# A message layer whose node update moves into its edge pass, in a four-layer graph network on one Trainium2 core

### What is the reference?

```python
def _L1_gnn_ref(node_states, edge_index, edge_rel_emb, W1, b1, W2, b2, Wn, bn, gamma, beta):
    src, dst = (edge_index[0], edge_index[1])
    m_input = jnp.concatenate([node_states[src], node_states[dst], edge_rel_emb], axis=-1)
    h = jax.nn.relu(m_input @ W1 + b1)
    messages = jax.nn.relu(h @ W2 + b2)
    agg = jax.ops.segment_sum(messages, dst, num_segments=node_states.shape[0])
    updated = node_states + jax.nn.relu(agg @ Wn + bn)
    return _layer_norm(updated, gamma, beta)
...
x = _layernorm(x + _L1_gnn_ref(x, edge_index, edge_attr_64, L1_gnn_W1, ...), axis=-1)
# third layer, first lines: k, q, v of every node by its type, then per edge
k = typed_linear(x, ntype, Wk).reshape(N, H, Dh)
q = typed_linear(x, ntype, Wq).reshape(N, H, Dh)
v = typed_linear(x, ntype, Wv).reshape(N, H, Dh)
```

### What was edited?

`message_nodes` is dissolved into `messages`. A node block of 640 may start once the group `READY[g]` has been added; its work is cut into 13 parts, and `turns` gives one part to each turn of the edge loop, five turns behind that group. The fifth block starts after the last group. A flag computed in the first stage (`wide[3]`) chooses between this form and a slower one for other graphs. One-hot (64 columns for the whole group, instead of 32 for each tile) and edge features (64 columns) share the tile `mixed`; it is turned by four products instead of three, one copy takes it to `rhs`, and one product of 512 columns replaces the window's product and the four of the edge features. Sums of a group come as one window of 64 nodes, added once instead of four times. Loops over groups are written out, gather indices are read in place, and the rings of gathered rows and of edge features hold six groups instead of four. GpSimd no longer has a part in the node update. The core of the diff, of the code that is added:

```diff
+READY = [E // N * GN * (g + 1) // GE + 1 for g in range(NG - 1)] + [Q - 1]
...
                     dve.wait_ge(reached, 1)
+                    for g in range(NG - 1):
+                        dve.tensor_scalar(late[:, g:g + 1], rows[0:1, 0, READY[g] + 1:READY[g] + 2], float(GN * (g + 1)), float(GE), ALU.is_lt, ALU.mult).then_inc(reached, 1)
+                    dve.tensor_copy(late[:, NG - 1:NG], reach[:, 1:2]).then_inc(reached, 1)
...
+    def as_spread(eng, program):
+
+        reach = nc.values_load(wide[0:1, 3:4], engines=[eng.engine], min_val=0, max_val=GE,
+                               skip_runtime_bounds_check_because="every node has an edge of its own")
+        with eng.If(reach < REACH):
+            program(1, True)
+        with eng.Else():
+            program(GE // REACH, False)
 
...
+            gathered = tmp("gathered", [P, GS, J, D])
+            mixed = tmp("mixed", [P, HS, J, REACH + REL])
...
+            lhs, rhs = tmp("lhs", [P, WS, D]), tmp("rhs", [P, 2, GE])
...
+            def turns(early):
+
+                steps, at = {}, -1
+                for g in range(NG):
+                    at = max(READY[g] + 5 if early and g < NG - 1 else Q + 4, at + 1)
+                    for part in range(KN + 8):
+                        steps[at + part] = (g, part)
+                    at += KN + 7
...
+            def pool_program(pool):
+                for q in range(Q):
+                    hold(pool, h_mm, q - GS + 1)
+                    pool.nop(nofuse=True)
+                    for j in range(J):
+                        pool.indirect_dma_start(gathered[:, q % GS, j, :], None, msg_table,
+                                                bass.IndirectOffsetOnAxis(ap=src_idx[:, q * J + j:q * J + j + 1], axis=0)).then_inc(src_in[q % GS], 16)
...
+                    for w in range(nw):
+                        at = nw * q + w
+                        hold(sp, sides_mm, at - WS + 1)
+                        sp.dma_start(lhs[0:REACH, at % WS, :], msg_window[bass.ds(base + w * REACH, REACH), :]).then_inc(win_in[at % WS], 16)
...
+                    if part == KN + 7:
+                        late[t + 5] = g
+                    if t in late:
+                        store(late.pop(t))
...
+                def sides(q):
...
+                        for j in range(J):
+                            if w == 0:
+                                mm = pe.transpose(ps_t[:, j, :], mixed[:, s, j, :], ident[:, :])
...
+                def first_layer(q, w):
...
+                    pe.matmul(ps_h[q % 2][:, :, :], lhs[0:k, at % WS, :], rhs[0:k, at % 2, :], start=(w == 0), stop=False, skip_group_check=True).then_inc(sides_mm, 1)
...
+                def own(q):
+                    pe.wait_ge(src_in[q % GS], 16 * J * (q // GS + 1))
+                    for j in range(J):
+                        mm = pe.matmul(ps_h[q % 2][:, j, :], gathered[:, q % GS, j, :], ident[:, :], start=False, stop=True, skip_group_check=True)
...
+                def collect(q):
...
+                            picked = mixed[:, q % HS, j, 0:REACH] if w == 0 else hot[:, w - 1, j, :]
+                            mm = pe.matmul(ps_a[:, :], message[:, q % 2, j, :], picked, start=(j == 0), stop=(j == J - 1))
...
+                def update(g, half):
+                    pe.wait_ge(added, nw * (min(READY[g], Q - 1) + 1))
+                    hold(pe, n_out, 2 * g + half)
+                    for k in range(K4 * half, KN if half else K4):
+                        mm = pe.matmul(ps_n[:, k % K4, :], of_nodes(agg1, g, k), wn[:, :], start=True, stop=True)
...
+                for t, g, part in turns(early):
+                    if nw == 1:
+                        if 0 <= t - 1 < Q:
+                            first_layer(t - 1, 0)
+                            own(t - 1)
+                        if t < Q:
+                            sides(t)
+                        if 0 <= t - 2 < Q:
+                            send(t - 2)
+                        if 0 <= t - 3 < Q:
+                            collect(t - 3)
...
+                    if g is None:
+                        continue
+                    if part < 2:
+                        update(g, part)
+                    if 6 <= part < KN + 6:
+                        turn(KN * g + part - 6)
+                    if 7 <= part < KN + 7:
+                        project(KN * g + part - 7)
...
+                def mark(q):
...
+                    dve.tensor_tensor(mixed[:, q % HS, :, 0:REACH], steps_down[:, 0:REACH].unsqueeze(1).to_broadcast([P, J, REACH]), near, ALU.is_equal).then_inc(marked, 1)
...
+                def add(q):
...
+                        hold(dve, added, at)
+                        dve.tensor_tensor(agg1[:, to], agg1[:, to], ps_a[:, :], ALU.add).then_inc(added, 1)
...
+                for t, g, part in turns(early):
+                    if nw == 1:
+                        if t + 2 < Q:
+                            mark(t + 2)
+                        if 0 <= t - 4 < Q:
+                            add(t - 4)
+                        if 0 <= t - 2 < Q:
+                            bias(t - 2)
...
+                    if g is None:
+                        continue
+                    if part < 2:
+                        update(g, part)
+                    if part == 3:
+                        norm(g)
+                    if part == 5:
```

More of the change, by code:

```diff
@@ L112, in build @@
     through = sb("through", [H, Q + 2])
[L113 removed]
+    wide = sb("wide", [1, 4], I32)
     lane = sb("lane", [P, P // WIN])
@@ L1257, in messages @@
[L1257 to L1263, removed]
@@ L1264, in messages @@
-            src_in, win_in, attr_in, marked, h_mm = (pair(n, S) for n in ("src_in", "win_in", "attr_in", "marked", "h_mm"))
-            staged = pair("staged")
-            h_out, m_mm, biased, m_out, a_mm = (pair(n) for n in ("h_out", "m_mm", "biased", "m_out", "a_mm"))
+            GS, WS, HS = 6, 4, 6
+            C = 3 * D
+            PASSES = GE // REACH
+            w2 = tmp("w2", [P, D])
+            b1, b2 = tmp("b1", [P, 1]), tmp("b2", [P, D])
+            gathered = tmp("gathered", [P, GS, J, D])
@@ new lines, in messages @@
+            mixed = tmp("mixed", [P, HS, J, REACH + REL])
+            hot, steps_down = tmp("hot", [P, PASSES - 1, J, REACH]), tmp("steps_down", [P, GE])
+            lhs, rhs = tmp("lhs", [P, WS, D]), tmp("rhs", [P, 2, GE])
+            hidden, shifted, message = (tmp(n, [P, 2, J, D]) for n in ("hidden", "shifted", "message"))
+            ps_t, ps_m, ps_a = psum("ps_t", [P, J, P]), psum("ps_m", [P, J, D]), psum("ps_a", [P, REACH])
+            ps_h = [psum(f"ps_h{s}", [P, J, D]) for s in range(2)]
@@ L1267, in messages @@
+            weights_in, win_in, attr_in, src_in = sem("weights_in"), pair("win_in", WS), pair("attr_in", HS), pair("src_in", GS)
+            cleared, tail_in, marked, turned, copied, sides_mm, h_mm, h_out, m_mm, biased, m_out, a_mm, added = (sem(n) for n in
+                ("cleared", "tail_in", "marked", "turned", "copied", "sides_mm", "h_mm", "h_out", "m_mm", "biased", "m_out", "a_mm", "added"))
             full = (E - (Q - 1) * GE) // P
             rest = E - (Q - 1) * GE - full * P
-            LOADS = Q // S
@@ L1271, in sync_program @@
[L1271 to L1347, removed]
@@ L1401, in messages @@
-            with nc.Block() as block:
-                @block.gpsimd
-                def _(pool):
-                    gathers(pool, idx, src_idx, staged, gathered, msg_table, src_in, [(h_mm, 1)])
-                @block.sync
-                def _(sp):
-                    both_ways(sp, lambda nw: sync_program(sp, nw))
-                @block.tensor
-                def _(pe):
-                    both_ways(pe, lambda nw: pe_program(pe, nw))
-                @block.scalar
-                def _(act):
-                    both_ways(act, lambda nw: act_program(act, nw))
-                @block.vector
-                def _(dve):
-                    both_ways(dve, lambda nw: dve_program(dve, nw))
@@ L1423, in message_nodes @@
-    def message_nodes(agg1):
-        with ExitStack() as ctx:
-            tmp, psum, sem, pair = scope(ctx, "n1")
-            C = 3 * D
             wn, bn, gamma, beta = tmp("wn", [P, D]), tmp("bn", [P, D]), tmp("gamma", [P, D]), tmp("beta", [P, D])
@@ L1433, in message_nodes @@
             types, mask = tmp("types", [P, NG, KN], I32), tmp("mask", [P, NT, NG * KN])
-            r1, y, z, v, kept, y2 = (tmp(n, [P, 2, KN, D]) for n in ("r1", "y", "z", "v", "kept", "y2"))
+            r1, y, z, v, y2 = (tmp(n, [P, 2, KN, D]) for n in ("r1", "y", "z", "v", "y2"))
             masked, xt = tmp("masked", [P, 2, KN, NT, D]), tmp("xt", [P, 2, NT, D])
-            rows = tmp("rows", [P, 2, KN, 2 * D])
-            q_rows = tmp("q_rows", [P, 2, KN, D])
+            rows, q_rows = tmp("rows", [P, 2, KN, 2 * D]), tmp("q_rows", [P, 2, KN, D])
             stats, mean_var = tmp("stats", [P, 2, KN, 6]), tmp("mean_var", [P, 2, KN, 2])
```

(256 more changed lines are left out.)

281 lines of the change are left out of this document (75 added, 206 removed).

### What does the profiler show before the change?

One profiled execution on the slowest core, in us unless ns is written; L12 is line 12 of the kernel. 1 busy time (PEld: TensorE's weight loads), 2 busy tenths in 40 slices (PEclk: granted clock), 3 DMA queues, 4 the chain that ended last, 5 costly groups with the idle time before them and its releaser, 6 DMA issues. The chain is left out here.

```text
span 3279.4 us, 47591 instructions
## 1 busy us (share of the span) xinstructions
PE 2154.2 (66%) x10935; PEld 1873.2 (57%) x10935; DVE 1683.5 (51%) x5452; ACT 945.0 (29%) x3043; POOL 2044.5 (62%) x1817
## 2 busy tenths in 40 slices
PE   5458888876859999995646666776535555555530
PEld 3357777765748888885435556666434444444430
DVE  3367777775123333334526666667664444444426
ACT  2356666652124444442200000000012222222210
POOL 3577776730017777772157777770548888888883
PEclk9655555555559999997765555555666666666655
DMA  5655544420513333331044444440035555555545
GB/s 212 234 147 146 144 137 135 138 78 17 193 49 91 89 90 90 90 92 37 37 130 133 131 133 137 135 134 12 12 81 80 80 78 79 79 79 79 79 52 180
DMA packets 322945, 340.02 MB, mean 104 GB/s; under 512 B 118323, under 2 KB 240880, under 8 KB 321466
## 3 DMA queue, kind: packets, MB, share of 16 engines
q0 software_dynamic: 113152, 163.68, 24.3%
q1 hardware_dynamic: 209626, 174.53, 17.8%
HBM read 264.10 MB, written 75.48 MB: 104 GB/s over the span
## 5 line engine op out<-in xcount | busy, mean ns | idle before, releaser
L2352 POOL DMA_INDIRECT side<-e_merged,e_row x416 | 649.4, 1561 | 142.7 <-issue 107.3
L655 POOL DMA_INDIRECT e_gathered<-rel_src_table,rel_idx x416 | 436.3, 1049 | 203.3 <-issue 121.2
L1696 POOL DMA_INDIRECT e_kv<-kv_table,e_idx x416 | 421.4, 1013 | 126.0 <-issue 124.9
L434 POOL DMA_INDIRECT e_gathered<-msg_src_table,e_idx x416 | 399.6, 961 | 125.7 <-issue 116.2
L1223 ACT COPY e_spread<-e_ps_t 32x128 f32<-32x128 f32 x832 | 212.0, 255 | 375.4 <-PE e_ps_t L2262 350.2
L2262 PE MATMUL e_ps_t<-ident,e_onehot 128*128 128x128 f32 x104 | 46.7, 451 | 389.9 <-DVE e_onehot L1215 389.9
L1743 PE MATMUL e_ps_q<-e_window,e_spread 64*128 64x128 f32 x832 | 214.6, 437 | 111.5 <-DMA e_window<-q_table 72.2
L712 PE MATMUL e_ps_a<-e_typed,e_rel 128*128 128x72 f32 x832 | 206.0, 429 | 98.9 <-DVE e_typed L836 98.9
L698 PE MATMUL e_ps_r<-e_window,e_spread 64*128 64x128 f32 x832 | 215.3, 437 | 67.0 <-DMA e_window<-rel_dst_table 37.9
L1743 PEld LDWEIGHTS e_ps_q<-e_window,e_spread 64*128 64x128 f32 x832 | 185.0, 325 | 127.2 <-DMA e_window<-q_table 93.8
L2262 PEld LDWEIGHTS e_ps_t<-ident,e_onehot 128*128 128x128 f32 x104 | 18.3, 176 | 416.9 <-DVE e_onehot L1215 416.9
(11 more groups left out here) (419 smaller groups left out, 4658.3 us busy)
## 6 DMA issues: line engine op xcount, KB each, us to landing
e_src_all<-src_padded SPq DMA_DIRECT2D x104, 256.0 KB
e_keys<-tile_keys SPq DMA_DIRECT2D x104, 128.0 KB
e_window<-rel_dst_table SPq DMA_DIRECT2D x416, 32.0 KB
e_offsets<-group_offsets SPq DMA_DIRECT2D x104, 128.0 KB
e_attr<-in_edge_attr_dram SPq DMA_DIRECT2D x103, 128.0 KB
rel_src_table<-t_up SPq DMA_DIRECT2D x5, 2560.0 KB
n_parts<-side SPq DMA_DIRECT2D x40, 320.0 KB
side<-n_zeros SPq DMA_DIRECT2D x48, 256.0 KB
```

Of the source, the lines that this page charges most:

```text
L434: pool.indirect_dma_start(to[:, u, j, :], None, table, bass.IndirectOffsetOnAxis(ap=numbers[:, half, u * J + j:u * J + j + 1], axis=0)).th ...
L655: pool.indirect_dma_start(gathered[:, q % GS, j, :], None, rel_table, bass.IndirectOffsetOnAxis(ap=rel_idx[:, q * J + j:q * J + j + 1], ax ...
L1696: pool.indirect_dma_start(kv[:, slot, j, :], None, kv_table, bass.IndirectOffsetOnAxis(ap=idx[:, half, k * J + j:k * J + j + 1], axis=0)). ...
L2352: pool.indirect_dma_start(side[copy], bass.IndirectOffsetOnAxis(ap=row[:, s4, j:j + 1], axis=0), merged[:, s4, j, :], None, compute_op=ALU ...
```

### What were the times without the change?

| what | before |
|---|---|
| measured time, median of 3 runs | 3277.3 us (3277.1 to 3277.54) |
| profiled execution: time, span of its trace | 3281.18 us, 3279.4 us |
| mean granted TensorE clock, share of full | 0.645 |
| busy over the whole span: PE, PEld, DVE | 2154.2 us, 1873.2 us, 1683.5 us |
| busy over the whole span: ACT, POOL | 945.0 us, 2044.5 us |
| message layer's gathers (POOL, line 434), 416 of them | 399.6 us busy, 125.7 us idle before them |
| third layer's gathers (POOL, line 1696), 416 of them | 421.4 us busy, 126.0 us idle before them |
| message layer's copies of the turned one-hots (ACT, line 1223) | 105.1 us |

### What happened to the run time?

The kernel now needs 3.0% less time.

The changed kernel takes 3178.5 us as the median of four runs (3175.4 to 3180.5), the kernel before 3277.4 us: a ratio of 0.9696, 95% interval 0.9684 to 0.9708, or 98.9 us less.

What follows compares the result with a forecast made beforehand. Gathers and TensorE were taken to bound the edge pass almost equally. Behind it 164 - 65 = 99 us go, plus 5 from the pass, less 4 for delayed turns: 3177 us predicted, between 3155 and 3212.

Steps and rivals of the forecast that it cites:

- The pass keeps its length: Edge pass: the gathers stay 416 and 1.25 us apart, so the pass keeps about 520 us.
- two limits almost on each other: Edge pass: GpSimd's gathers, 525.3 us for all 416, and TensorE, busy 97.21 of 100 us at full clock.
- Room on TensorE, about 0.9 us a turn: Edge pass: seven of TensorE's 37 records a group go, about 0.9 us of 5.1, leaving room for node work.
- 5 us from the index copies: Edge pass: the index copies that go shorten the pass by only 5 us.
- 4 us lost to delayed turns: Edge pass: 4 us taken off the gain for turns delayed, as by VectorE's normalizations.
- 65 us of tail, in three terms of 20, 25 and 20: Last gather's end to the third layer's first instruction: an estimated 65 us stay of 164, saving 99.
- The drain of the last group: Behind the last gather: draining the last group takes about 20 us.
- The last block up to its masked rows: Behind the pass: the last node block takes about 25 us, against 1519.7 to 1640.9 for five.
- The rest: From the last block's masked rows to the third layer's start: about 20 us, as before, with no barrier between.
- The ring of six lets GpSimd run on: Edge pass: the six-group ring lets GpSimd run on while VectorE's normalizations delay a turn; no size of its own.
- The strongest way to the other side: Edge pass: idling TensorE falls to half clock, some 320 us more, ending near 3490 us; chance of slower 0.08.

### Why was the prediction right?

**The main cause.** Four of the five node blocks and the loads of their weights now run while gathers are issued, so that between the last gather's end and the third layer's first instruction 65.25 us are left of 164.3 us. That is 99 us, of which the pass itself gave back 2; the kernel became 98.9 us faster. 100 had been forecast (3177 us; 3178.5 measured).

**The pass keeps its length: held.** The forecast rested on two limits almost on each other, GpSimd's gathers every 1.25 us and TensorE's products, of which the change lightens only one. With a quarter of the gathers left out, the kernel before took 3278.0 us in one run, no less than with all (3277.6), and GpSimd waited 130.2 us for TensorE. With the lighter first layer alone and the node update behind the pass as before, TensorE was busy 83 us of 100 and the kernel took 3262.9 us, only 14.7 us less than before. Taking either limit away by itself leaves the other.

**Room on TensorE, about 0.9 us a turn: held, and needed.** A turn without node work takes 3.98 us on TensorE; 4.1 had been forecast. When the one product was split into five again, with the node update left in the pass, the kernel took 3240.2 us, 61.7 us more than the changed one: GpSimd waited 55.1 us for free slots, and the tail grew by 21 us. So the lighter first layer alone gains 14.7 us and the moved node update without the shared product 37.3 us, 52 us added up; both in one kernel gain 98.9 us. The node work lives on the room that the shared product makes, and the room is worth little without that work. Little of it is left over: with a quarter of the gathers left out, the changed kernel took 3167.9 us in one run, 10.6 us less than with all.

**5 us from the index copies, 4 us lost to delayed turns: the first about right, the second for another reason.** With the lighter first layer alone the gathers took 526.1 us (399.5 busy and 126.6 between), 3.7 less than the 529.8 from the first to the end of the last before. In the changed kernel they take 532.1 us, as their busy time grew from 399.6 to 405.6 us. Delayed turns cost GpSimd next to nothing: its waits for TensorE are 3.7 us, none longer than its usual gap of 0.30 us. The 4 us taken off for them cover most of the 6 us by which the gathers themselves became longer, by luck.

**65 us of tail, in three terms of 20, 25 and 20: the sum came right in part by luck.** The drain of the last group, forecast at 20 us, took 19.3 us, but half of it is the backlog of a node block, which the forecast did not name: TensorE reached the last group only at 1510.68, 12.4 us after the end of its gather on GpSimd, because the fourth block was still being projected in turns of 6 us. With the lighter first layer alone the last sum came 9.5 us after the last gather. The last block up to its masked rows took 17.4 us, not 25; the forecast had taken a fifth of what five blocks and their weight loads took together. The rest took 28.6 us, not 20. Its first step of 128 nodes took 6 us, since TensorE had idled for 13.7 us and its clock was at half (six records took 3.83 us, at the full clock 2.10). Every further step takes 3.6 us from copy to copy, where the kernel before, with two PSUM tiles for the turnings and four for the products, began one every 2.27 us (as from 1641.57 to 1643.84). The changed kernel has one tile of each, and TensorE and ScalarE wait for each other in the trace; that more tiles would mend it was not tried. The two errors of 8 us cancel.

**The ring of six lets GpSimd run on: true, a small term.** With four slots GpSimd waited 12.5 us for TensorE instead of 3.7, and the kernel took 3184.8 us against 3178.5, with intervals that overlap.

**The clock fell only in places.** The strongest way to the other side was that a TensorE with pauses in every turn would drop to half its clock. With the lighter first layer alone it paused for 17 us of every 100, and the granted clock was 1.00. In the changed kernel the mean was 0.97 from 1000 to 1490 us: the clock fell to half a few times, most often after longer waits for VectorE's sums in the turns with normalizations (2.50 us before eight records that took 1.94 us instead of 1.00). By that mean it was at half for an estimated 30 us, most of them there, which cost TensorE an estimated 15 us of work (half of the 30). The forecast had no such term; no gather waited for it longer than its usual gap.

### What carries over to other kernels?

When two engines limit a pass at the same pace, lightening one gains next to nothing in that pass, but the room is real: fill it with work from a stage that stands behind the pass alone. Count the room in a turn (here 5.0 us of gathers less 3.98 us of products) against the work to be moved before moving it, since what overflows comes back twice, as held gathers and as a longer tail. What is moved should be done some turns before the pass ends; the last block put in still costs its backlog behind the end.

### What did the runs show of the hardware?

A gather that begins while VectorE works on two tiles in SBUF mostly takes longer. The timeline of VectorE and GpSimd in the changed kernel has, first, a gather that begins 0.10 us after a marking (line 1579), and then a marking that begins within a gather:

```profile
1060.43 0.43 DVE L1579 TENSOR_TENSOR e_mixed<-e_steps_down,minus_near_t 128x256 f32<-128x256 f32 x1
1060.53 1.16 POOL L1323 DMA_INDIRECT e_gathered<-msg_src_table,src_idx  x1 [0.30 <-issue]
...
1205.78 0.95 POOL L1323 DMA_INDIRECT e_gathered<-msg_src_table,src_idx  x1 [0.30 <-issue]
1206.42 0.42 DVE L1579 TENSOR_TENSOR e_mixed<-e_steps_down,minus_near_t 128x256 f32<-128x256 f32 x1
```

The first gather takes 1.16 us instead of 0.95; in the second case neither is longer. Counted over the pass, 57 of the 416 gathers begin within such an instruction, and 45 of them take 1.0 us or more; the 57 hold 9.3 of the 10.0 us by which all gathers together exceed 0.95 us each. A gather that begins 0.3 us or more after a usual marking (0.42 us) keeps its 0.95 us (eight of eight). With the lighter first layer alone 76 gathers begin within one, but half of them that late, and only 24 take 1.0 us or more. Many of the long gathers of the changed kernel come 4 us apart, in turns in which TensorE catches up and the markings fall in step with the gathers' starts. By this count it is most of the growth of the mean gather, from 961 to 975 ns; no run tried it by itself.

The Trainium skill, page "SBUF — State Buffer", section "Who interferes with whom", says that a VectorE instruction with two SBUF inputs contends with a GpSimd instruction that reads SBUF; by the page's section "Summary: rules for kernel authors" the one that comes second is blocked until the first has finished. The trace agrees for a gather begun during such an instruction (0.21 us more), but not the other way round: a marking begun within a gather was not held up (0.42 us; the 57 markings begun so in the pass took 0.41 to 0.45 us).
